# A doubled scratch made pair by pair, and a second queue for the first loads

**Profile.** How to read it: one execution, slowest core, us unless ns; L and a number is a source line. 1 busy time by engine, 2 the same in 40 slices (tenths; PEclk the granted TensorE clock), 3 DMA queues, 4 the chain that set the end, 5 groups by cost and what they waited for, 6 DMA issues and landing times.

```text
span 1075.4 us, 15902 instructions
## 1 busy us (share of the span) xinstructions
PE 1032.9 (96%) x4760; PEld 340.3 (32%) x4760; DVE 944.0 (88%) x513; ACT 780.5 (73%) x1329; POOL 872.9 (81%) x200
## 2 busy tenths in 40 slices
PE   2797999999999999999999999999999999999997
PEld 0232233333333333333333333333333333333332
DVE  2796989898998989989998998989899898989974
ACT  2774777778778787877768786777877778787772
POOL 0793996978789697887978789698878969788792
PEclk9799999999999999999999999999999999999998
DMA  9988949296592938749294782939569193864201
GB/s 213 278 226 263 229 103 235 48 216 137 128 221 53 230 76 195 158 94 222 58 228 105 166 187 66 219 69 224 129 139 214 40 231 82 202 151 113 64 1 59
DMA packets 52537, 163.29 MB, mean 152 GB/s; under 512 B 12720, under 2 KB 15024, under 8 KB 52272
## 3 DMA queue, kind: packets, MB, share of 16 engines
q1 hardware_dynamic: 52464, 162.32, 65.0%
HBM read 160.69 MB, written 9.96 MB: 159 GB/s over the span
## 4 chain that ended last, share of the span: by engine, by line
PE 86%; DMA 6%; SPq 3%; ACT 2%; issue 1%; DVE 1%; ACTq 0%; DVEq 0%
PE acc L528 86%; DMA x_twice<-xt 5%; SPq L210 2%; DVE zv L346 1%; ACT xk L403 1%; ACT half L403 1%; SPq L199 1%; SPq L195 0%; PE xk L554 0%; DMA x0rep<-xt 0%; ACT act_sb L389 0%; SPq L231 0%; DVE sums L322 0%; ACT xk L431 0%; ACT xk L444 0%
## 5 line engine op out<-in xcount | busy, mean ns | idle before, releaser
L294 POOL TENSOR_TENSOR zp<-x0rot,half 128x2048 f32<-128x2048 f32 x192 | 871.8, 4575 | 181.3 <-ACT half L403 180.2
L346 DVE TENSOR_TENSOR zv<-x0rot,xk 128x2048 f32<-128x2048 f32 (+1 forms) x416 | 893.7, 2198 | 112.4 <-ACT xk L403 62.0
L528 PE MATMUL acc<-zv,w_sb 128*64 128x512 f32 x3200 | 730.0, 599 | 38.1 <-DVE zv L346 36.8
L528 PEld LDWEIGHTS acc<-zv,w_sb 128*64 128x64 f32 x3200 | 227.4, 138 | 506.5 <-issue 424.8
L528 PE MATMUL acc<-zp,w_sb 128*64 128x512 f32 x1536 | 362.5, 593 | 0.0
L403 ACT COPY xk<-act_sb 32x512 f32<-32x512 f32 x512 | 297.3, 581 | 67.6 <-DVE zv L346 61.5
L403 ACT COPY half<-act_sb 32x512 f32<-32x512 f32 x512 | 315.5, 616 | 8.0 <-ACT act_sb L389 0.9
L389 ACT ACTIVATE act_sb<-acc 128x512 f32<-128x512 f32 x96 | 57.4, 598 | 171.6 <-PE acc L528 171.2
L528 PEld LDWEIGHTS acc<-zp,w_sb 128*64 128x64 f32 x1536 | 109.9, 137 | 219.1 <-issue 215.9
L431 ACT COPY xk<-half 128x512 f32<-128x512 f32 x128 | 70.9, 587 | 1.6
L322 DVE TENSOR_REDUCE sums<-act_sb 128x512 f32 (+1 forms) x96 | 65.1, 678 | 7.9 <-ACT act_sb L389 7.9
(11 more groups left out here) (3 smaller groups left out, 0.3 us busy)
## 6 DMA issues: line engine op xcount, KB each, us to landing
x0rot<-x_twice SPq DMA_DIRECT2D x384, 256.0 KB, 8.4
x0rot<-x_twice SPq DMA_DIRECT2D x256, 128.0 KB, 8.7
x0rep<-xt SPq DMA_DIRECT2D x128, 128.0 KB, 2.8
x_twice<-xt SPq DMA_DIRECT2D x6, 1280.0 KB, 23.1
out<-rows SPq DMA_DIRECT2D x2, 672.0 KB, 4.4
w_sb<-w SPq DMA_DIRECT2D x2, 512.0 KB, 17.1
x_twice<-xt SPq DMA_DIRECT2D x4, 128.0 KB, 3.8
out<-rows SPq DMA_DIRECT2D x1, 192.0 KB, 2.0
```

Source lines behind the costliest of these rows:

```text
L294: i = nc.gpsimd.tensor_tensor(zp[:, zi], x0rot[:, slot, CH * c:CH * c + CH, :], half1[:, o % 2, :].unsqueeze(1).to_broadcast([128, CH, PAI ...
L346: i = nc.vector.tensor_tensor(zv[:, z % NZV, 0:na], x0rot[:, slot, a:a + na, :], xk[:, :].unsqueeze(1).to_broadcast([128, na, PAIRW]), ALU ...
L528: last = nc.tensor.matmul(acc[k % 2][K * blk:K * blk + K, :], lhsT, z[:, i, BLK * blk:BLK * blk + BLK], start=first, stop=end)
```

**Timings so far.**

| | before |
|---|---|
| median of 3 runs | 1077.61 us (1074.85 to 1078.28) |
| the profiled execution | 1077.22 us, span 1075.4 us |
| PE busy | 1032.9 us (96%) |
| DVE busy | 944.0 us (88%) |
| POOL busy | 872.9 us (81%) |
| ACT busy | 780.5 us (73%) |
| PE idle before L528 for zv of DVE | 36.8 us in 8 waits |
| of it in the first 45 us | 26.3 us in 4 waits, the first 15.4 us |
| DMA share, 0 to 10 us / 10 to 20 us | 0.67 / 1.04 |
| DMA share, 200 to 400 us | 0.63 |

**Task.**

```python
x0 = embeddings                     # (2048, 32, 16)
xk = x0
for W in (W0, W1, W2):              # (32, 32, 64), (32, 64, 64), (32, 64, 64)
    xk = relu(einsum('bmd,bhd,mhk->bkd', x0, xk, W))
    outs.append(sum(xk, axis=2))
y = concatenate(outs, axis=1)       # (2048, 192)
```

**Modification.** The scratch is copied for one pair at a time (two copies of 128 KB) instead of in five pieces of 1, 1, 10, 10 and 10 pairs. Pairs 0 to 4 are copied at the start, and from pair 3 on each pair's loads are followed by the copy for the pair two further. Three semaphores in turn tell of the copies. ScalarE's queue issues half of the first pair's x0rep and of its first three groups, and all of W0; SyncE's queue issues the other half. On SyncE, pair 1's copy comes ahead of all loads of rotations, and W1 ahead of pair 1's first group.

```diff
+        def load_rep(eng, p, parity, qs=range(Q)):
+            for q in qs:
+                eng.dma_start(x0rep[M * q:M * q + M, parity, :], xt[:, bass.ds(p * PAIRW, PAIRW)]).then_inc(rep_landed[parity], 16)
+
+        def load_group(eng, p, slot, g, qs=range(Q)):
+            a0, na = LOADS[g][0], len(LOADS[g])
+            for q in qs:
+                window = twice[Q * a0 + q:Q * a0 + q + M, bass.ds(p * PAIRW, PAIRW)]
+                src = bass.AP(tensor=window.tensor, offset=window.offset, ap=[[N, M], [Q * N, na], [1, PAIRW]])
+                eng.dma_start(x0rot[M * q:M * q + M, slot, a0:a0 + na, :], src).then_inc(x_landed[slot][g], 16)
...
-            cuts = [0, 1, 2, 12, 22, 32]
-            def make_twice(i):
-                lo, hi = cuts[i] * PAIRW, cuts[i + 1] * PAIRW
+            def make_twice(p, u=None):
+                cols = bass.ds((p if u is None else u * 6 + p) * PAIRW, PAIRW)
                 for copy in range(2):
-                    sp.dma_start(twice[M * copy:M * copy + M, lo:hi], xt[:, lo:hi]).then_inc(twice_made[i], 16)
+                    sp.dma_start(twice[M * copy:M * copy + M, cols], xt[:, cols]).then_inc(twice_made[p % 3], 16)
+            def wait_twice(p, u=None):
+                n = 32 * (p // 3 + 1)
+                sp.wait_ge(twice_made[p % 3], n if u is None else u * 64 + n)
...
             make_twice(0)
+            load_rep(sp, 0, 0, range(2))
             make_twice(1)
+            wait_twice(0)
+            for g in range(3):
+                load_group(sp, 0, 0, g, range(2))
+            load_rep(sp, 1, 1)
             sp.dma_start(w_sb[1][:], w1).then_inc(w12_landed[1], 16)
+            wait_twice(1)
+            for g in range(3):
+                load_group(sp, 1, 1, g)
+            for p in range(2):
+                for g in range(3, len(LOADS)):
+                    load_group(sp, p, p, g)
+            make_twice(2)
             sp.dma_start(w_sb[2][:], w2).then_inc(w12_landed[2], 16)
-            make_twice(2)
-            sp.wait_ge(twice_made[2], 32)
+            make_twice(3)
             sp.wait_ge(xk0_ready[0], 1)
-            load_pair(2, 2, 0)
-            make_twice(3)
+            load_rep(sp, 2, 0)
+            wait_twice(2)
+            for g in range(len(LOADS)):
+                load_group(sp, 2, 2, g)
             make_twice(4)
-            sp.wait_ge(twice_made[3], 32)
...
-                sp.wait_ge(twice_made[4], 32)
-                load_pair(p if u is None else u * 6 + p, p % NX, p % 2)
+                wait_twice(p, u)
+                at = p if u is None else u * 6 + p
+                load_rep(sp, at, p % 2)
+                for g in range(len(LOADS)):
+                    load_group(sp, at, p % NX, g)
+                if u is not None or p + 2 < NPAIR:
+                    make_twice(p + 2, u)
...
+            load_rep(act, 0, 0, range(2, Q))
+            act.wait_ge(w0_zeroed, 2)
+            act.dma_start(w0_sb[:, 0:4, :], w0[:, 0:4, :]).then_inc(w0_landed, 16)
+            act.dma_start(w0_sb[0:32, 4, :], w0[0:32, 4, :]).then_inc(w0_landed, 16)
+            act.dma_start(w0t_sb[32:128, 0, :], w0t[32:128, 0, :]).then_inc(w0_landed, 16)
+            act.dma_start(w0t_sb[:, 1:4, :], w0t[:, 1:4, :]).then_inc(w0_landed, 16)
+            act.wait_ge(twice_made[0], 32)
+            for g in range(3):
+                load_group(act, 0, 0, g, range(2, Q))
             period(When(0))
```

More of the change, by code:

```diff
@@ L163, in build @@
         w0_summed = sem("w0_summed")
-        twice_made = [sem(f"twice_made{i}") for i in range(5)]
+        twice_made = [sem(f"twice_made{i}") for i in range(3)]
         x_landed = [[sem(f"x_landed{s}_{g}") for g in range(len(LOADS))] for s in range(NX)]
@@ L188, in _ @@
         def _(sp):
-            cuts = [0, 1, 2, 12, 22, 32]
-            def make_twice(i):
-                lo, hi = cuts[i] * PAIRW, cuts[i + 1] * PAIRW
+            def make_twice(p, u=None):
+                cols = bass.ds((p if u is None else u * 6 + p) * PAIRW, PAIRW)
                 for copy in range(2):
-                    sp.dma_start(twice[M * copy:M * copy + M, lo:hi], xt[:, lo:hi]).then_inc(twice_made[i], 16)
-            def load_rep(cols, parity):
-                for q in range(Q):
-                    sp.dma_start(x0rep[M * q:M * q + M, parity, :], xt[:, cols]).then_inc(rep_landed[parity], 16)
@@ L201, in load_pair @@
[L201 to L210, removed]
@@ L212, in _ @@
-            make_twice(0)
[L213 to L222, removed]
+                    sp.dma_start(twice[M * copy:M * copy + M, cols], xt[:, cols]).then_inc(twice_made[p % 3], 16)
@@ L223, in _ @@
+            def wait_twice(p, u=None):
+                n = 32 * (p // 3 + 1)
+                sp.wait_ge(twice_made[p % 3], n if u is None else u * 64 + n)
+            make_twice(0)
+            load_rep(sp, 0, 0, range(2))
             make_twice(1)
-            load_pair(0, 0, 0, rep=False, groups=[1, 2])
-            sp.wait_ge(twice_made[1], 32)
-            load_pair(1, 1, 1, groups=[0])
+            wait_twice(0)
+            for g in range(3):
+                load_group(sp, 0, 0, g, range(2))
@@ L227, in _ @@
+            load_rep(sp, 1, 1)
             sp.dma_start(w_sb[1][:], w1).then_inc(w12_landed[1], 16)
-            load_pair(1, 1, 1, rep=False, groups=[1, 2])
-            load_pair(0, 0, 0, rep=False, groups=[3, 4])
-            load_pair(1, 1, 1, rep=False, groups=[3, 4])
+            wait_twice(1)
[4 more added lines that the diff above has]
+                    load_group(sp, p, p, g)
```

**After the run.** The kernel now needs 1.4% less time.

The changed kernel takes 1062.26 us (median of 4 runs, 1060.87 to 1062.88) against 1076.93 us before (four runs, one more than in the table): 14.7 us less, ratio 0.9859 (95% interval 0.9838 to 0.9880). The profiled execution took 1060.87 us, span 1059.1 us.

The account below looks back on a forecast made before the run. The prediction took TensorE to bound the kernel once filled, so only its losses at the start could be won: 1077.6 - 10.0 - 0.5 = 1067.1 us. It predicted 1067 us, range 1062.5 to 1070.

Parts of the forecast that it names:

- main term: From 80 to 200 us: without large scratch copies, pair 3 loads some 18 us sooner and TensorE gets back 10.0 us.
- The extra copies in the middle: Each pair adds 256 KB of copies to DMA engines 0.63 busy, behind the pair's own load: costs nothing.
- the second term of the sum, the start: First loads: bytes, not issuing, set the pace after 10 us; 0.5 us won, with 2 to 3 us possible.
- The gap: TensorE's loss from 80 to 200 us around the wait for pair 3: 10.0 us, lower clock after it included.
- The feared cost: Per-pair copies delay 29 later loads, TensorE waits 0.5 us a pair: 14.5 us, about 1082 us; slower given 0.03.

**Why the prediction was right in its main term and too small in the other.**

**The main cause of the gain is that the large copies into the doubled scratch no longer stand before pair 3's load.** This was forecast at 10.0 us from the matmuls missing between 80 and 200 us; the trace after has 562 in that stretch where 512 were, 50 times 0.214 us, 10.7 us. With the per-pair scratch and all loads on one queue the kernel took 1065.58 us against 1077.8, 12.2 us less (10.3 to 15.3) of the 14.7; with the large copies put back and the two queues kept, it took 1075.26 us, and VectorE again waited 10.06 us for pair 3.

**The extra copies in the middle cost nothing that shows**, as forecast: the DMA share from 200 to 400 us rose from 0.63 to 0.69, and TensorE was busy for 199.48 of 200 us. Behind the first 45 us it waited for VectorE for 2.7 us in the whole run.

**The step that failed is the second term of the sum, the start.** The prediction said that the DMA engines were full after 10 us, so that bytes and not issuing set the pace, and gave the start, with its second queue, 0.5 us. Measured, the start is worth 14.7 less 10.7, some 4 us (5.1 us between the two profiled executions: 244 matmuls by 80 us where 220 were). The order of the loads, with W1 ahead, gives about what was forecast: on one queue 222 matmuls by 80 us, 0.4 us. The missing part is the second queue: 22 matmuls, 4.7 us, by the traces. In time it shows less sharply: the large copies put back and the two queues kept, the kernel took 2.5 us less than before (1.0 to 3.6), and one queue against two differs by some 2.5 us with intervals that overlap. A DMA share of 1.04 was read as the engines at their limit; but at a share of 1.03 they moved 226 GB/s with one queue and 334 with two.

**Why two queues carried more.** SyncE's half of pair 0 goes to partitions 0 to 63, ScalarE's to 64 to 127, at the same time. In four kernels with pair 0 loaded so, the rate from 10 to 15 us was 301, 308, 334 and 343 GB/s. With the queues dealt so that both wrote the same 32 partitions, both were active and 226 GB/s came of it, and the kernel took 1066.71 us against 1074.77, 8.1 us less instead of 14.7. With pair 1, its x0rep and W1 cut in the same halves, the rate was 340 to 343 GB/s up to 25 us. With ScalarE's half of pair 1 running ahead, beside loads of which a part went to partitions 64 to 127 as well, it was 236 GB/s. And SyncE's queue alone moved 377 and 381 GB/s, in the kernel with one queue and in the one before, for the 1 us in which W1 landed in all 128 partitions. This is a hint and no more, as with the large copies put back the same load shows no such peak (184 to 209 GB/s from 21 to 24 us).

The Trainium skill, page SBUF — State Buffer, section "Door 1: The DMA port swizzle", says that partitions 0 to 63 reach only 8 of 16 DMA ports, no more than 0 to 31, and partitions 64 to 127 the other 8, and gives about 218 GB/s for 8 ports. The traces agree nearly: 224 to 238 GB/s in most windows of 5 us in which the loads filled one half at a time, a little above that figure. The Trainium skill, page SBUF — State Buffer, section "Can I just issue two DMAs to hit both halves?", answers no, with 6% gained; here 226 became 301 to 343 GB/s, 33% or more, and the measurement decides. Whether two different quarters of one half also stay slow had no run of its own.

**How 4 us come of it.** Of the 5.1 us between the two profiled executions, 3.2 us are less idle time of TensorE in the first 80 us (26.3 to 23.1 us); the rest, 1.9 us, goes with the higher mean clock (0.96 instead of 0.91 in these 80 us). Stage 0 of TensorE ends at 21.42 us instead of 23.32, so ScalarE's spread ends and GpSimd starts at 31.92 instead of 34.09 us. Pair 1's first product starts at 26.05 instead of 27.44 us. And after TensorE's wait for pair 1 the granted clock is at half for some 6.8 us instead of 13.5 (worked out from the windows: before, 0.93 from 20 to 30 us, 0.50 from 30 to 40, 0.93 from 40 to 55; after, 0.80, 0.86 and 1.00). With TensorE kept busy over that wait the one-queue kernel had its clock at 1.00 and 1.7 us more of TensorE's work done by 80 us; the times themselves do not resolve it (ratio to the kernel before 0.9877 with, 0.9881 without).

**The range.** Its lower end, 1062.5 us, meant a gain of 15.1 us from the 1077.6 us that the prediction started from. The gain of 14.7 us lies within that; the time lies 0.24 us below the end because the kernel before took 0.7 us less in the comparison. So the end itself was missed by chance, but the size of the start was missed by more than that: 0.5 us with 2 to 3 us possible were named, about 4 came. The gap gave 0.7 us more than forecast. The feared cost, later loads by the per-pair copies, did not appear: from 36.21 us TensorE runs without a wait up to 112 us, the end of the stretch looked at, and the 2.7 us of later waits are far from the 14.5 us that this cost would have been.

**What to carry to other kernels.**

A DMA share near 1 says that the engines have packets in hand, not that they move what they can: compare GB/s between stretches at the same share before calling a stretch bound by bytes. Where loads fill 32 or 64 partitions each, issue two streams that write the lower and the upper 64 partitions at the same time, in equal halves and in the same order. And a bulk copy that feeds many later loads holds up the next of them until all of it has landed: copy first what the next load needs.

**What the runs showed of the hardware that was not expected.**

- One stream of 32-partition loads mostly moved 224 to 238 GB/s, two streams into opposite halves 301 to 343, two into the same 32 partitions 226, all at a DMA share of 1.01 to 1.05. The Trainium skill, page DMA: Bandwidth & Descriptors, section "Issuing engines are not separate DMA queues", says that a second issuing engine only saves issue time; the 226 GB/s agree with it, the 301 to 343 do not.
- The rate of the first loads was worth less than it seems: with 340 GB/s up to 25 us instead of 15 the kernel was not measurably faster (ratio 0.9853 beside 0.9859). TensorE then waited 2.58 us for GpSimd, whose start at 32.24 us was no earlier than the 31.92 us of the changed kernel.
- The low clock after a wait can outlast the wait: before, TensorE stood 6.55 us and was then at half clock until about 42 us, 12 us into its work (with one more stop of 2.60 us in it); with pair 1's second product started 3.4 us sooner (30.45 instead of 33.81 us) it was back at about 33 us. What sets this was not tested.
